# A three-layer transformer block on one core: relative-position terms in one matmul pass, loads moved into the steps, another order of pieces

## What was changed

It changes the relative terms, the normalisation of layer A, the placing of loads, the routing counts and the order of pieces on all engines.

- The relative tables become float32r with 64 columns in place of 128 (`rel_w` [P, 28, 64]), `s_q` float32r. The 128 rows of the contraction now hold, per head parity, the query's high half, its low half, and both again; the tables hold their high half against the first pair and their low half against the second. The result is 64 partitions wide and holds the relative terms only. DVE and ACT set the tables once (`tables_high`, `tables_low`).
- The queries go into `qs_a` by DMA: ACT and DVE make a high and a low half (`queries_a`, `low_queries_a`), eight transfers per image fill `s_q` (two before), POOL brings the halves into window order (`query_windows`, six copies per image), and four transfers (`query_rows_in_a`) put them into rows 64 to 127. `split` and its companions then handle 29 rows. The window marks are put in once by POOL (`marked`).
- `values_a` writes in token order, in 24 matmuls per group in place of 16; `normalise_a` uses layer B's form; the next group waits for its first transpose (`dn_a`).
- Loads for the MLP, the routing and layer B are pieces of step 0 on SP; the fills are spread over three steps; the pads of the keys go straight to `ks_a` without a scratch in memory.
- The counts of the routing take bf16 operands. `norm` is cut in two (`sums_for_*` and `norm_*`), so that other work can stand between.

```diff
-            rel_w = sb("rel_w", [P, 2 * WS, P])
+            rel_w = sb("rel_w", [P, 2 * WS, SLOT], F32R)
-            s_q = sb("s_q", [P, PAIRS, TOK])
-            rel_sum = sb("rel_sum", [P, PAIRS, TOK])
+            s_q = sb("s_q", [P, PAIRS, TOK], F32R)
+            rel_sum = sb("rel_sum", [SLOT, PAIRS, TOK])
...
+        rel_loads = [(rel_raw[first:first + HD, :, REL * e:REL * (e + 1)], a["rel_tables"][0:HD, :, REL:SLOT])
+                     for e in range(2) for first in range(SLOT * e, SLOT * (e + 1), HD)]
...
             def queries_in_a(i):
+                for low, ready in enumerate((qh_a, ql_a)):
+                    sp.wait_ge(ready, i + 1)
+                    for e in range(2):
+                        for part in range(2):
+                            first = SLOT * e + 2 * HD * part + HD * low
+                            sp.dma_start(s_q[first:first + HD, :, :].bitcast(F32), staged_a[:, 2 * low + e, :]
+                                         ).then_inc(s_in_a, 16)
+
+            def query_rows_in_a(i):
+                if i:
+                    sp.wait_ge(av_a, GROUPS * i)
+                for low, first in enumerate((HIGH, LOW)):
+                    sp.wait_ge(qw_a, 2 * i + low + 1)
+                    for twice in range(2):
+                        sp.dma_start(qs_a[first + twice:first + 2 * HD:2, :, :].bitcast(F32),
+                                     staged_a[:, 8 + 2 * low:10 + 2 * low, :]).then_inc(q_in_a, 16)
...
+            gp.wait_ge(marks_in, MARKS_IN)
+            hold(gp)
+            for dst, src in zip(win_order(qs_a[0:SLOT, :, :]),
+                                window_pieces(yx(marks.unsqueeze(1).to_broadcast([SLOT, HEADS, TOK])))):
+                ins = gp.tensor_copy(dst, src)
+            ins.then_inc(marked, 1)
...
+            def query_windows(i):
+                for low, ready in enumerate((qh_a, ql_a)):
+                    gp.wait_ge(ready, i + 1)
...
+                    for dst, src in zip(win_order(staged_a[:, 8 + 2 * low:10 + 2 * low, :]),
+                                        window_pieces(yx(staged_a[:, 2 * low:2 * low + 2, :]))):
+                        ins = gp.tensor_copy(dst, src)
+                    ins.then_inc(qw_a, 1)
...
-                    dv.stream_shuffle(den[:, :], src, [HD] * 32).then_inc(dn_a, 1)
+                    dv.transpose(o_cols[:, :], BANK_Z[:, 0:TOK]).then_inc(dn_a, 1)
                     dv.wait_ge(dn_a, done)
-                    dv.reciprocal(den[:, :], den[:, :]).then_inc(rc_a, 1)
-                    dv.wait_ge(rc_a, done)
-                    for dst, val, d in zip(window_pieces(yx(o_a[:, g:g + 1, :])), win_order(src.unsqueeze(1)),
-                                           win_order(den[:, :].unsqueeze(1))):
-                        ins = dv.tensor_tensor(dst[:, 0], val[:, 0], d[:, 0], ALU.mult)
-                    ins.then_inc(ot_a, 1)
+                    after(dv.reciprocal(sums_a[:, :], blocks[:, :, HD]))
+                    after(dv.tensor_tensor(blocks[:, :, 0:HD + 1], blocks[:, :, 0:HD + 1],
+                                           sums_a[:, :].unsqueeze(2).to_broadcast([P, TOK // 32, HD + 1]),
+                                           ALU.mult))
+                    dv.transpose(o_a[:, g, :], o_cols[:, :]).then_inc(ot_a, 1)
...
-                dst = bank[:, j * 96:(j + 1) * 96].rearrange("p (g x) -> p g x", g=PAIRS)
+                dst = bank[0:SLOT, j * 96:(j + 1) * 96].rearrange("p (g x) -> p g x", g=PAIRS)
                 return pe.matmul(dst, rel_w[:, table, :], toks, start=True, stop=True)
...
                         if p > 2:
-                            pe.wait_ge(ot_a, GROUPS * i + p // 2 - 1)
+                            pe.wait_ge(dn_a, GROUPS * i + p // 2 - 1)
```

More of the change, by code:

```diff
@@ L371, in go @@
                         sp.wait_ge(blank_set, 1)
-                    each = FILLS // 8
-                    if i < 2:
-                        for n in range((4 * i + j) * each, (4 * i + j + 1) * each):
+                    if i < FILLED:
+                        part, parts = 4 * i + j, 4 * FILLED
+                        for n in range(FILLS * part // parts, FILLS * (part + 1) // parts):
                             rows = xs_dram[4 * P * n:4 * P * (n + 1)].rearrange("(k p) d -> p k d", p=P)
@@ L528, in last @@
                 tile_rows(10)
+                for i in c:
+                    store_t2(i)
                 tile_rows(11)
@@ L953, in step @@
                     exp_b(1)(i)
+                for i in a:
+                    rel_rows(3)(i)
+                for i in c:
                     exp_b(2)(i)
@@ L1157, in norm @@
                 ins.then_inc(ag[k], 1)
+            def norm(i, k, src, dst):
                 dv.wait_ge(rs[k], i + 1)
@@ L1577, in last @@
                     choose(i)
+                tile_columns(4)
+                for i in e:
                     weigh(i)
@@ L1845, in values_a @@
             def values_a(g):
+                z = [piece[:, 0] for piece in window_pieces(yx(BANK_Z[:, 0:TOK].unsqueeze(1)))]
                 for k in range(2):
@@ L1857, in values_a @@
                         r = 32 * (h % 4)
[L1858 to L1859 removed]
+                        first = 2 * WIN + k * OUT
+                        pe.matmul(z[1][r:r + 32], v_a[:, 2 + k, h, :],
+                                  probs_a[:, slot // 2 % 3, slot % 2, first:first + EDGE],
+                                  start=(k == 0), stop=(k == 1))
+                for k in range(2):
+                    for slot in range(4 * g, 4 * g + 4):
+                        h = head_of(slot)
+                        r = 32 * (h % 4)
+                        first = 2 * WIN + k * OUT
+                        ins = pe.matmul(z[2][r:r + 32], v_a[:, 2 + k, h, :],
+                                        probs_a[:, slot // 2 % 3, slot % 2, first + EDGE:first + OUT],
                                         start=(k == 0), stop=(k == 1))
@@ L2019, in count @@
                 counts = routing(i)[1]
-                pe.matmul(counts, before[:, :], both[:, :, :].rearrange("p t e -> p (t e)"), start=True, stop=False)
+                pe.matmul(counts, before16[:, :], both[:, :, :].rearrange("p t e -> p (t e)"), start=True, stop=False)
                 pe.matmul(counts[:, NE:2 * NE], ones[:, :], both[:, 0, :], start=False, stop=False)
@@ L2166, in step @@
                     rel_columns(3)(i)
+                for i in b:
+                    fc1(0)(i)
                 for i in c:
```

605 lines of the change are left out of this document (346 added, 259 removed).

## The program it belongs to

```
layer A   windowed attention: norm; windows of 14 x 14 (the image is padded to 28 x 28, four windows);
          qkv = x W + b; 12 heads of 16; scores = q k / 4 + rel_h[y, key row] + rel_w[x, key column],
          where rel_h = q . Rh and rel_w = q . Rw are taken from tables of 27 rows per direction;
          softmax, times v, projection, residual; then norm, 192 -> 768, gelu, 768 -> 192, residual
layer B   causal attention over the 256 tokens of an image, 12 heads of 16, residual
layer G   norm, gate over 8 experts, softmax, the best two; each expert is 192 -> 768, gelu, 768 -> 192;
          the two outputs weighted and added, residual
```

## Where the time went without the edit

| | us |
|---|---|
| runs (three) | 894.43, 907.41, 911.28; median 907.41 |
| profiled execution, its own time | 902.76 |
| its span, first to last instruction | 900.5 |
| PE busy | 775.0 (86%) |
| DVE busy | 457.3 (51%) |
| ACT busy | 334.8 (37%) |
| POOL busy | 135.1 (15%) |

### One profiled run, no edit

How to read it: one execution, slowest core, us unless ns; L and a number is a source line. 1 busy time by engine, 2 the same in 40 slices (tenths; PEclk the granted TensorE clock), 3 DMA queues, 4 the chain that set the end, 5 groups by cost and what they waited for, 6 DMA issues and landing times.

```text
span 900.5 us, 15570 instructions
## 1 busy us (share of the span) xinstructions
PE 775.0 (86%) x5670; PEld 677.1 (75%) x5670; DVE 457.3 (51%) x1114; ACT 334.8 (37%) x724; POOL 135.1 (15%) x241
## 2 busy tenths in 40 slices
PE   5359989989988998998899899886868899999990
PEld 3347867877877886887688688675757899999990
DVE  3172465675765767356576756655354422222223
ACT  5103134443442442334145244233336344444430
POOL 5000000001201111020112102102121321212210
PEclk9965789998997997589699799869989799999996
DMA  7890762102102111010211120073832111111116
GB/s 223 215 223 10 168 160 80 38 18 75 55 23 70 46 37 56 25 52 20 72 46 36 36 75 25 28 211 98 256 80 83 55 41 41 46 41 40 42 36 218
DMA packets 56032, 72.16 MB, mean 80 GB/s; under 512 B 6371, under 2 KB 45119, under 8 KB 55703
## 3 DMA queue, kind: packets, MB, share of 16 engines
q1 hardware_dynamic: 52550, 64.17, 26.2%
q0 software_dynamic: 3408, 7.02, 2.3%
HBM read 27.26 MB, written 23.17 MB: 56 GB/s over the span
## 4 chain that ended last, share of the span: by engine, by line
PE 72%; DVE 16%; issue 3%; SPq 2%; DMA 2%; ACT 2%; POOL 2%; DVEq 0%; ACTq 0%; POOLq 0%
PE ps L2070 8%; PE ps L1727 7%; PE ps L1728 6%; PE ps L1769 6%; PE ps L2053 6%; PE ps L2054 6%; PE ps L1912 3%; PE ps L1813 3%; PE ps L1885 3%; DVE max_rows_a L1212 3%; PE ps L1851 3%; PE ps L1936 3%; PE ps L1837 3%; DVE den L1232 3%; PE ps L1732 2%
## 5 line engine op out<-in xcount | busy, mean ns | idle before, releaser
L2053 PE MATMUL ps<-rows_t,w_tile 97*128 97x128 f32 x468 | 91.1, 276 | 2.1 <-DVE rows_t L1442 2.1
L2054 PE MATMUL ps<-rows_t,w_tile 96*128 96x128 f32 x468 | 90.5, 274 | 0.0
L2070 PE MATMUL ps<-w_exp,hid_t 128*128 x468 | 85.0, 333 | 1.9 <-DVE y_out L1450 1.4
L1274 DVE TENSOR_REDUCE max_b<-ps 128x3 f32<-128x384 f32 x96 | 48.9, 550 | 68.7 <-PE ps L1953 67.4
L1769 PE MATMUL ps<-s_q,rel_w 128*128 128x96 f32 x512 | 80.3, 319 | 2.1 <-DMA s_q<-staged_a 1.1
L1433 DVE COPY w_tile<-w_exp 96x768 f32 x39 | 21.7, 556 | 114.6 <-PE ps L2054 112.9
L2070 PEld LDWEIGHTS ps<-w_exp,hid_t 128*128 128x128 f32 x468 | 76.9, 194 | 3.4 <-issue 3.3
L1769 PEld LDWEIGHTS ps<-s_q,rel_w 128*128 128x128 f32 x512 | 73.8, 207 | 3.1 <-DMA s_q<-staged_a 1.7
L839 ACT ACTIVATE probs_a<-ps 98x392 f32<-98x392 f32 x96 | 47.9, 499 | 75.2 <-PE ps L1840 72.9
L2053 PEld LDWEIGHTS ps<-rows_t,w_tile 97*128 97x128 f32 x468 | 72.9, 191 | 3.0 <-DVE rows_t L1442 3.0
L2054 PEld LDWEIGHTS ps<-rows_t,w_tile 96*128 96x128 f32 x468 | 71.0, 191 | 0.0
(11 more groups left out here) (224 smaller groups left out, 1676.0 us busy)
## 6 DMA issues: line engine op xcount, KB each, us to landing
xs_dram<-blank SPq DMA_DIRECT2D x32, 388.0 KB, 8.9
w_exp<-in_e_w SPq DMA_DIRECT2D x16, 576.0 KB
ks_a<-staged_a SPq DMA_DIRECT2D x32, 192.0 KB, 3.4
qs_b<-staged_b SPq DMA_DIRECT2D x32, 192.0 KB, 3.0
ks_b<-staged_b SPq DMA_DIRECT2D x32, 192.0 KB, 3.2
tile_x<-xs_dram SPq DMA_DIRECT2D x39, 97.0 KB, 1.9
w_exp<-y_dram SPq DMA_DIRECT2D x8, 384.0 KB, 5.8
rel_w<-in_rel_tables SPq DMA_DIRECT2D x1, 1792.0 KB, 9.6
```

The lines of the kernel that those rows point to most:

```text
L1274: ins = dv.tensor_reduce(max_b3[:, h, :], BANK_C[:, h % 3, 0:384].rearrange("p (a k) -> p a k", a=3), AX.X, ALU.max, negate=True).then_inc ...
L2053: pe.matmul(dst, w1_tile[t % 2][:, 0, cols], rows_t[t % 2][:, 0, :], start=True, stop=False)
L2054: ins = pe.matmul(dst, w1_tile[t % 2][0:DC, 1, cols], rows_t[t % 2][0:DC, 1, :], start=False, stop=True)
L2070: ins = pe.matmul(TILE_Y[:, 0:D], hid_t[t % 2][:, f, :], w_exp[:, bass.ds(e, 1), 2 * MLP + f * D:2 * MLP + (f + 1) * D].rearrange("p e d - ...
```

## Forecast, written ahead of the run

PE was taken as the busiest engine in full steps, the head as DVE's. Start -2, step 1 -8, six full steps -39.8, step 8 -6, `last` +3 sum to -52.8: from 902.76 to 850 us, range 822 to 886.

## On the chip

New time over old: 0.907, so faster.

The changed kernel took 819.42 us (median of four runs, 814.17 to 823.01) against 906.96 (894.43 to 911.28) for the kernel before: a ratio of 0.907, 95% interval 0.896 to 0.918. The forecast was 850, range 822 to 886. Of the mechanism one part, the relative matmuls, came as it was priced; the other parts were mis-sized or missed, as the last sections show.

What follows compares the result with a forecast made beforehand.

Steps and rivals of the forecast that it cites:

- Relative matmuls: In each full step, 32 one-pass float32r matmuls at 85 ns replace 64 records, gaining 6.8 us of PE time.
- Normalisation: Layer A's new form saves DVE 3.9 us per step, of which 1.0 us per full step shortens the path.
- late next: In full steps, DVE and ACT work between relative terms and split does not shrink; 1.4 us given back.
- Head: At each full step's start, earlier reductions gain 0.6 us, since all DVE pieces stay in the stretch.
- rival 4: All full steps run at the slow clock of 0.76, ending slower at 917 us; chance 0.07.
- rival 2: No step loses its clock and relative matmuls cost 45 ns, giving 829 us; chance 0.12.
- The lost step: Among the six full steps, one still loses its clock, costing 13.5 us, as before.
- Step 1 and step 8: First and last image steps: -8 us from relative matmuls and normalisation, and -6 us from lost waits.
- Start: Before the image steps: 52.9 us against 54.7, -2, with masks and POOL's marks (7.4 us) in line.
- rival 6: In the start, POOL's copies run at the dear rate, +20 us, giving 870 us; chance 0.05.
- `last`, tiles and tail: After the image steps: +3 us in `last` for a possible wait for one expert's weights; tiles and tail 0.
- The rivals of 877 and more: In the steps: clock lost in more steps, 877 to 890, 0.15; gain becoming DVE waits, 877, 0.11; all slow, 917, 0.07.

Runs made afterwards that it cites:

- e1: Changed kernel with the 32 relative matmuls per image reading float32 operands, so each is recorded twice; 861.05 us.
- e2: Changed kernel with layer A's normalisation in the old form (128 x 256 reciprocal, one product, bank held to its end); 851.09 us.
- e9: Changed kernel with two-pass relative matmuls, old normalisation and DVE's old head all at once; 900.23 us, ratio 1.006 to the kernel before.
- e4: Kernel before the change with only the step head's pieces in the new order, on DVE and PE; 868.45 us, ratio 0.969 to the kernel before.
- e3: Changed kernel with DVE doing layer B's norm and the choice of experts ahead of the first two reductions of the maxima, as before; 832.27 us.
- control: The changed kernel run once more, unedited, for comparison with the follow-up runs; 817.77 us.
- e5: Changed kernel with the kernel before's lists of pieces for `last` on all five engines; 808.29 us.
- e8: Changed kernel with both a new order of the start's pieces and the kernel before's lists for `last`; 800.27 us, ratio 0.883 to the kernel before.
- e10: Changed kernel with the kernel before's lists for `last` on SP and POOL alone; 814.72 us.
- e7: Changed kernel with the start's pieces in another order on DVE, POOL, ACT and SP, such as image 0's norm ahead of the masks; 811.95 us.
- e6: Changed kernel with tile 0's scatter ahead of the last norm's reciprocal root and the tokens' load behind the store of layer B's result; 822.03 us.

## Looking back

### Where the forecast was right, and where it went wrong

**Relative matmuls: right.** 6.8 us per full step was forecast, e1 measured 6.4. The price of 85 ns lies between the 55 of a group behind its like and the 103 to 115 of one behind other work (four in 0.41 and 0.46 us).

**Normalisation: mis-sized.** 1.0 us per step of DVE's 3.9 was put on the path, with PE's other work as cover; e2 measured 3.2 per step and 4.5 in step 8. That step failed because the cover was taken from the trace of before: there PE waits only 1.5 us in six full steps for these pieces, in the new order 2.9 per step (e2). The one-pass matmuls took little of the cover away, since in e9, with two passes, PE still waits 2.3 per step. The timelines show another reason. Before, DVE began the piece 0.2 us after PE's values were done (223.20 and 223.43 us); in e9 it begins 1.6 later (289.33 and 290.90), behind one of layer B's reductions and a half of the queries or keys. No edit tried DVE's order there by itself. The forecast wrote that DVE's work "is late next" and gave 1.4 us back for it, but did not apply the thought to the DVE work that the change itself removed.

```profile
PE ps L1885 <- DVE o_a L1236: 1.5, 6, 0.3
```

**Head: mis-sized.** 0.6 us was forecast since all DVE pieces stay in the stretch. e4 measured up to 4.0 us for the head's order on DVE and PE together, and e3 2.2 for DVE's first pieces. What was overlooked: the pieces stay, but PE's idle time moves. In the kernel before, the clock rose with it, 0.93 to 0.97 over the step, and 3.4 of e4's 4.0 us are PE's busy time; in the changed kernel, e3's loss is a longer wait for DVE at the same busy time of PE. The Trainium skill (TensorE: Matmul & The Clock Gate, Why this matters for your kernels) says that gaps between bursts bring the low clock back; the rows of the head before agree (2.53 of 4 us of work, then 0.50). The forecast used the rule by name only against the change, in rival 4, though it speaks as well for an order that fills the gaps; rival 2, which had shorter idle for it, got 0.12.

**The lost step: wrong.** One step at 13.5 us dearer was kept. None of the eight profiles with the new order whole in the steps (control, e5 to e8, e10, the first, and e1) has a full step more than 4.1 us over its typical one. Why the kernel before lost it in one step and not in others stays open; it was seen in one profile.

**Step 1 and step 8:** -14.1 and -13.6 (-9.1 in the control) against -8 and -6. For step 8 the reasons are the same: e2 and e3 take back 4.5 and 3.4 us of it. For step 1 they are not shown. e2's profile has 6.1 us more than the control's and e3's 3.1, but e3's edit moves nothing there, and e8's profile has 6.0 more than e7's with the same lists. With all three undone step 1 still takes 61.0, not 67.6. The new head alone takes it to 58.1 (e4, clock 0.81 against 0.64), so much of these 6.6 us may be the part of that order which e9 keeps.

**Start: right in part.** 52.9 was forecast, 55.5 measured. The masks held DVE's first norm, as forecast, but the marks held nothing. They cost 3.06 us where 7.4 were taken, in three large copies: 1.0 ns per element and partition, where six smaller copies had shown 2.4. The root, the windows (27.9) and the split came about as forecast; the queries' transfers landed 4.58 us after the last issue, not 2.9. So rival 6 did not come. The six window copies took 2.73 us beside DVE's subtraction of the tables (22.81 to 26.86 us), which has two inputs in SBUF, 2.2 times their 1.23 in a quiet stretch. The rule of the Trainium skill (GPSIMD Engine Reference, Specifications), that GpSimd shares SBUF interfaces with VectorE and meets contention from such instructions, agrees; the price here was 1.5 us.

**`last`, tiles and tail: wrong.** +3 and 0 were forecast, +18.6 measured, about 13 of it by the lists of `last` (e5, e8). The step that failed is the one that looked for edits in `last` on SP and DVE and priced the wait for expert 6's weights (2.39 us, inside its bounds), but not the other lists: on PE, tile 0's transposes, whose rows come out of a chain of scatters, stand ahead of layer B's maxima, and PE stands 9.74 us before them. That wait is read from the timeline; e10 shows only that the loss is not mainly in SP's and POOL's lists. And it took "the tiles" as untouched, while a load of 1536 KB was moved in among them; moving that load elsewhere among the tiles won nothing (e6).

Of the rivals, the second (829: no step loses its clock, the matmul is cheaper) came nearest, by its first half: the matmul saved 6.4 us per step and not 8.1. The rivals of 877 and more spoke of a wait that moves to DVE, or of a clock that falls as PE has less to do. Neither came: the first profile's full steps run at 0.90 to 1.00. e2 and e3 show that the first would have come in part without the change's edits on DVE.

### What to carry to other kernels

When a change writes the order of pieces anew, price each of its edits in the new order: the cover that the trace of before shows may be gone, and here 1.0 us became 3.2. An order of pieces on the engine that is not the bound is worth pricing by where it puts the idle time of the matmul engine, not only by its sum. And read the tail's lists too: here they cost about 13 us, and the longest wait in them, 9.74 us, stands before a piece whose input comes from far, queued ahead of the chain that ends last.

### What the runs showed of the hardware

Beside a transfer of 1536 KB among the tiles, an indirect scatter took 5.79 us where the median is 2.3, and PE's wait behind it was followed by twelve matmuls at 3.73 us in place of 1.97. Moving the transfer did not help as long as tiles were running: in e6 a tile's rows took 5.01 us to land beside it. In e5 it ran beside the end of layer B, as in the kernel before, and the chain shows no such stall behind it; but e5 changes all five lists, so that this is not shown for the transfer alone.

Six copies on GpSimd took 1.23 us in a quiet stretch, 2.73 beside a two-input VectorE subtraction and 4.54 beside VectorE casts.
